# Graph attention on one core: adj in whole tiles, contiguous 32x32 transposes on VectorE, moves inside SBUF

**Profiler page.** The page is one execution under the profiler, slowest core; times in us unless marked ns, Lnnn a source line. Parts: engine busy times, 40 slices in busy tenths (PEclk is TensorE's granted clock), DMA queues, the critical chain, the costliest instruction groups (busy, mean ns, idle before and its releaser), DMA issues.

```text
span 717.2 us, 7435 instructions
## 1 busy us (share of the span) xinstructions
PE 633.8 (88%) x2325; PEld 352.1 (49%) x2325; DVE 673.1 (94%) x1392; ACT 531.2 (74%) x422; POOL 182.6 (25%) x206
## 2 busy tenths in 40 slices
PE   4388897999879999799989999799997999979998
PEld 3244443555435554455444554355544554445554
DVE  3699999999989999999998999999999999999995
ACT  4377778678787778867788678876788777786772
POOL 0045311441224420343204441144311442000020
PEclk9699999999989999999998999999999999999999
DMA  8999989999999985999959999799879998967101
GB/s 242 253 283 276 235 245 280 245 228 184 287 287 243 247 269 130 284 223 257 276 174 270 226 220 243 213 253 242 258 149 268 257 231 273 261 157 138 59 1 58
DMA packets 180600, 160.00 MB, mean 223 GB/s; under 512 B 6992, under 2 KB 138192, under 8 KB 179664
## 3 DMA queue, kind: packets, MB, share of 16 engines
q1 hardware_dynamic: 180560, 159.52, 90.3%
HBM read 151.06 MB, written 8.45 MB: 222 GB/s over the span
## 4 chain that ended last, share of the span: by engine, by line
DVE 60%; PE 20%; issue 14%; ACT 3%; SPq 2%; DMA 1%; DVEq 0%; ACTq 0%
DVE block L324 26%; DVE sq_t L333 22%; PE yT_ps L413 14%; PE at_ps L404 4%; DVE xn L341 4%; DVE out_sb L355 2%; DVE part_max L324 2%; ACT block L273 2%; SPq L174 1%; DMA adj_sq<-in_adj_dram 1%; DVE z_inv L338 1%; PE side_ps L419 1%; DVE neg_max L379 1%; DVE f_new L349 1%; ACT block L300 0%
## 5 line engine op out<-in xcount | busy, mean ns | idle before, releaser
L413 PE MATMUL yT_ps<-block,xn 128*128 128x512 f32 x1024 | 494.2, 606 | 28.2 <-ACT yT_sb L280 27.9
L300 ACT ACTIVATE block<-block,neg_max 128x2048 f32<-128x2048 f32 x128 | 256.6, 2005 | 166.9 <-DVE neg_max L379 166.9
L333 DVE STREAM_TRANSPOSE sq_t<-adj_sq 128x1024 f32<-128x1024 f32 x128 | 275.6, 2153 | 9.5 <-DMA adj_sq<-in_adj_dram 9.5
L413 PEld LDWEIGHTS yT_ps<-block,xn 128*128 128x128 f32 x1024 | 181.6, 197 | 159.1 <-issue 156.2
L273 ACT ACTIVATE block<-f_all,f_new 128x2048 f32<-128x2048 f32 x128 | 254.5, 1989 | 1.0 <-DVE f_new L362 1.0
L404 PEld LDWEIGHTS at_ps<-ident,adj_pe 128*128 128x128 f32 x1024 | 158.6, 205 | 165.4 <-DVE part_max L324 83.4
L404 PE MATMUL at_ps<-ident,adj_pe 128*128 128x128 f32 x1024 | 173.0, 294 | 36.4 <-DVE part_max L324 34.9
L324 DVE CUSTOM_DVE_ANT_0 block<-at_ps,block 128x512 f32<-128x512 f32 x256 | 168.8, 707 | 9.0 <-PE at_ps L404 8.9
L324 DVE CUSTOM_DVE_ANT_0 block<-sq_t,block 128x1024 f32<-128x1024 f32 x128 | 158.0, 1234 | 0.0
L238 POOL TENSOR_TENSOR products<-x_in,wa_rows 128x512 f32<-128x512 f32 x56 | 71.9, 1283 | 322.2 <-DVE part_max L324 253.8
L253 POOL TENSOR_TENSOR out_sb<-x_in,bias_sb 128x512 f32<-128x512 f32 x32 | 42.2, 1321 | 180.9 <-DVE part_max L324 142.9
(11 more groups left out here) (23 smaller groups left out, 44.4 us busy)
## 6 DMA issues: line engine op xcount, KB each, us to landing
adj_pe<-in_adj_dram SPq DMA_DIRECT2D x32, 2048.0 KB, 11.7
adj_sq<-in_adj_dram SPq DMA_DIRECT2D x128, 512.0 KB, 12.2
x_in<-in_x_dram SPq DMA_DIRECT2D x8, 1024.0 KB, 5.9
f_all<-f_dram SPq DMA_DIRECT2D x7, 1024.0 KB, 4.9
out_dram<-out_sb SPq DMA_DIRECT2D x7, 1024.0 KB, 10.4
bias_sb<-in_L_gnn_bias_dram SPq DMA_DIRECT2D x1, 1024.0 KB, 10.3
out_dram<-out_sb SPq DMA_DIRECT2D x4, 256.0 KB, 2.0
f_dram<-f_new SPq DMA_DIRECT2D x7, 8.0 KB, 8.1
```

What stands on the lines that cost most here:

```text
L300: act.activation(E, E, ACT.Exp, bias=neg_max[:, k % 4:k % 4 + 1], scale=1.0, accum_out=z_sum[:, k % 4:k % 4 + 1]).then_inc(exp_done, 1)
L333: dve.transpose(sq_t[:].rearrange("p (c a) -> p c a", a=SQ), square[:, m]).then_inc(sq_made, 1)
L413: pe.matmul(yT_ps[:, c, :], xn[:, k % (LAG + 1), :], block[:, k % BLOCK_BUFS, cols(c)], start=(n == 0), stop=(n == BLOCKS - 1)).then_inc(m ...
```

**Old kernel.**

- median of three runs: 719.51 us
- the profiled execution: 718.95 us, its span 717.2 us
- VectorE (DVE) busy: 673.1 us, 94% of the span
- TensorE matmul (PE) busy: 633.8 us, 88%
- ScalarE (ACT) busy: 531.2 us, 74%
- GpSimd (POOL) busy: 182.6 us, 25%
- DMA queue of SyncE: 159.52 MB, packets' time 90.3% of 16 engines' span
- adj for TensorE: 32 loads of 2048 KB, median 11.7 us from issue to landing
- adj for the squares: 128 loads of 512 KB, median 12.2 us
- chain that ended last: DVE 60%, PE 20%, issue 14%

**Computes.**

```python
h = jnp.einsum('bnf,fo->bno', input, W)
f1 = h @ a1
f2 = h @ a2
e = f1 + jnp.swapaxes(f2, 1, 2)
e = jnp.where(e >= 0, e, 0.2 * e)
attention = jax.nn.softmax(adj * e, axis=1)
out = jnp.einsum('bij,bjo->bio', attention, h) + bias + input
```

**Change tried.** All of adj is now loaded as whole tiles of 128 rows with runs of 512 columns (2 KB), in two buffers in place of three. A block has 128 contiguous columns. VectorE transposes its 32x32 squares from contiguous runs of 32 elements, four blocks ahead in place of one, into a staging tile `sq_from`. For each pair of blocks SyncE then issues 16 transfers within SBUF, from quadrant q to quadrant g of `sq_to`, each 32 partitions with pieces of 256 elements (1 KB). The multiply reads `sq_to`. GpSimd in place of VectorE computes xn. The rows of x, out and bias now travel as runs of 128 elements (512 B). The f1 vector of the next batch is transposed on TensorE and stored and spread by ScalarE's DMA queue in place of SyncE's.

```diff
-UNIT_BUFS = 3
+UNIT_BUFS = 2
+PAIR = 2
+PAIR_BUFS = 2
+AHEAD = 4
...
-    adj_by_square = adj.rearrange("b (c r) (s q j) -> b s q r c j", r=SQ, q=QUADS, j=P)
-    x_rows = x.rearrange("b (s p m) f -> b p s (m f)", p=P, m=PER_UNIT)
-    out_rows = out.rearrange("b (s p m) f -> b p s (m f)", p=P, m=PER_UNIT)
-    bias_rows = bias.rearrange("(s p m) f -> p s (m f)", p=P, m=PER_UNIT)
-
-    f1_dram = nc.dram_tensor("f1_dram", [UNITS, CHUNK], F32).ap()
+    x_rows = x.rearrange("b (r p) f -> b p r f", p=P)
+    out_rows = out.rearrange("b (r p) f -> b p r f", p=P)
+    bias_rows = bias.rearrange("(r p) f -> p r f", p=P)
...
         adj_pe = sb("adj_pe", [P, UNIT_BUFS, PE_TILES, CHUNK])
-        adj_sq = sb("adj_sq", [P, UNIT_BUFS, SQUARES, P])
-        sq_t = sb("sq_t", [P, SQ_ROWS])
+        adj_sq = sb("adj_sq", [P, UNIT_BUFS, SQ_TILES, CHUNK])
+        sq_from = sb("sq_from", [P, PAIR_BUFS, PAIR, QUADS, SQ_RUN])
+        sq_to = sb("sq_to", [P, PAIR_BUFS, PAIR, QUADS, SQ_RUN])
...
-            def load_unit(u):
-                b, s, slot = u // UNITS, u % UNITS, u % UNIT_BUFS
-                consumed = PER_UNIT * (u - UNIT_BUFS + 1)
-                wait(sp, at_made, PE_CHUNKS * consumed)
-                sp.dma_start(adj_pe[:, slot], adj_by_tile[b, s, :, 0:PE_TILES]).then_inc(pe_landed[slot], 16)
-                wait(sp, sq_made, consumed)
-                for q in (0, 2, 1, 3):
-                    sp.dma_start(adj_sq[quad(q), slot], adj_by_square[b, s, q, :, PE_ROWS // SQ:]
-                                 ).then_inc(sq_landed[slot], 16)
+            def load_squares(u):
+                slot = u % UNIT_BUFS
+                wait(sp, sq_made, PER_UNIT * (u - UNIT_BUFS + 1))
+                sp.dma_start(adj_sq[:, slot], adj_by_tile[u // UNITS, u % UNITS, :, PE_TILES:]
+                             ).then_inc(sq_landed[slot], 16)
+
+            def load_tiles(u):
+                slot = u % UNIT_BUFS
+                wait(sp, at_made, PE_CHUNKS * PER_UNIT * (u - UNIT_BUFS + 1))
+                sp.dma_start(adj_pe[:, slot], adj_by_tile[u // UNITS, u % UNITS, :, 0:PE_TILES]
+                             ).then_inc(pe_landed[slot], 16)
+
+            def move_squares(i):
+
+                slot = i % PAIR_BUFS
+                sp.wait_ge(sq_made, PAIR * (i + 1))
+                wait(sp, s_done, PARTS * PAIR * (i - PAIR_BUFS + 1))
+                for turn in range(QUADS):
+                    for q in (0, 2, 1, 3):
+                        g = (q + turn) % QUADS
+                        sp.dma_start(sq_to[quad(g), slot, :, q, :], sq_from[quad(q), slot, :, g, :]
+                                     ).then_inc(sq_moved[slot], 16)
 
             def load_x(b):
 
                 wait(sp, xn_done, BLOCKS * (b - 1))
                 wait(sp, x_added, CHUNKS * (b - 1))
-                sp.dma_start(by_unit(x_in[:, b % 2]), x_rows[b]).then_inc(x_landed[b % 2], 16)
-
-            def spread_f1(b):
-                sp.wait_ge(sums_done, 2 * b - 1)
-                wait(sp, f1_spread, 16 * (b - 1))
-                sp.dma_start(f1_dram.rearrange("s (p m) -> p s m", m=PER_UNIT),
-                             f_new[:, b % 2, 0, :].rearrange("p (s m) -> p s m", m=PER_UNIT)).then_inc(f1_stored, 16)
-                sp.wait_ge(f1_stored, 16 * b)
-                wait(sp, leaky_done, BLOCKS * (b - 1))
-                sp.dma_start(f1_all[:, b % 2, :].rearrange("p (o i) -> p o i", o=1),
-                             f1_dram.rearrange("(o s) c -> o (s c)", o=1).partition_broadcast(P)
-                             ).then_inc(f1_spread, 16)
+                sp.dma_start(x_in[:, b % 2], x_rows[b]).then_inc(x_landed[b % 2], 16)
...
+            load_squares(0)
+            load_tiles(0)
+            load_squares(1)
+            move_squares(0)
+            move_squares(1)
+            load_tiles(1)
             for u in range(ALL_UNITS):
                 b, s = u // UNITS, u % UNITS
-                if s == 2 and b >= 1 and b + 1 < B:
+                if u + 2 < ALL_UNITS:
+                    load_squares(u + 2)
+                if s == 0 and b + 1 < B:
                     load_x(b + 1)
-                if s == 1 and b >= 1:
-                    spread_f1(b)
-                load_unit(u)
                 if u == 1:
-                    load_x(1)
-                if u == 2:
-                    sp.dma_start(by_unit(bias_sb[:]), bias_rows).then_inc(bias_landed, 16)
-                if s == 0 and b >= 2:
-                    store_out(b - 2)
-            store_out(B - 2)
+                    sp.dma_start(bias_sb[:], bias_rows).then_inc(bias_landed, 16)
+                if s == 2 and b > 0:
+                    store_out(b - 1)
+                if 2 * u + 2 < PAIRS:
+                    move_squares(2 * u + 2)
+                if u + 2 < ALL_UNITS:
+                    load_tiles(u + 2)
+                if 2 * u + 3 < PAIRS:
+                    move_squares(2 * u + 3)
...
+            def normalise(k):
+                b, n = k // BLOCKS, k % BLOCKS
+                pool.wait_ge(inv_done, k + 1)
+                wait(pool, mm_done, CHUNKS * (k - LAG))
+                pool.tensor_tensor(xn[:, k % (LAG + 1), :], x_in[:, b % 2, n, :],
+                                   z_inv[:, k % 4:k % 4 + 1].broadcast_to([P, F]), ALU.mult).then_inc(xn_done, 1)
+
+            pool.wait_ge(x_landed[0], 16)
             for k in range(TOTAL):
                 b, n = k // BLOCKS, k % BLOCKS
+                if k > 0:
+                    normalise(k - 1)
...
-                    dve.wait_ge(sq_made, k + 1)
-                    at, where = sq_t[:], slice(PE_ROWS, N)
+                    i = k // PAIR
+                    dve.wait_ge(sq_moved[i % PAIR_BUFS], 16 * MOVES * (i // PAIR_BUFS + 1))
+                    at = sq_to[:, i % PAIR_BUFS, k % PAIR].rearrange("p q i -> p (q i)")
+                    where = slice(PE_ROWS, N)
...
             def transpose_squares(k):
-                u, m = k // PER_UNIT, k % PER_UNIT
+                u, m, i = k // PER_UNIT, k % PER_UNIT, k // PAIR
                 slot = u % UNIT_BUFS
                 if m == 0:
-                    dve.wait_ge(sq_landed[slot], 16 * QUADS * (u // UNIT_BUFS + 1))
-                square = adj_sq[:, slot].rearrange("p c (a m) -> p m c a", m=PER_UNIT)
-                dve.transpose(sq_t[:].rearrange("p (c a) -> p c a", a=SQ), square[:, m]).then_inc(sq_made, 1)
-
-            def normalise(k):
-                b, n = k // BLOCKS, k % BLOCKS
+                    dve.wait_ge(sq_landed[slot], 16 * (u // UNIT_BUFS + 1))
+                if k % PAIR == 0:
+
+                    wait(dve, sq_moved[i % PAIR_BUFS], 16 * MOVES * (i // PAIR_BUFS))
+                tile = adj_sq[:, slot].rearrange("p t (m g a) -> p m g t a", m=PER_UNIT, a=SQ)
+                dve.transpose(sq_from[:, i % PAIR_BUFS, k % PAIR].rearrange("p g (t r) -> p g t r", r=SQ), tile[:, m]
+                              ).then_inc(sq_made, 1)
+
+            def invert(k):
                 dve.wait_ge(exp_done, k + 1)
+                wait(dve, xn_done, k - 3)
                 dve.reciprocal(z_inv[:, k % 4:k % 4 + 1], z_sum[:, k % 4:k % 4 + 1]).then_inc(inv_done, 1)
-                dve.wait_ge(inv_done, k + 1)
-                wait(dve, mm_done, CHUNKS * (k - LAG))
-                dve.tensor_scalar(xn[:, k % (LAG + 1), :], x_in[:, b % 2, n, :], z_inv[:, k % 4:k % 4 + 1], None,
-                                  ALU.mult).then_inc(xn_done, 1)
...
-                if k + 1 < TOTAL:
-                    transpose_squares(k + 1)
-            normalise(TOTAL - 1)
+                if k + AHEAD < TOTAL:
+                    transpose_squares(k + AHEAD)
...
-                    tile = adj_pe[:, slot, c * PER_CHUNK + r, :].rearrange("p (i m) -> p m i", m=PER_UNIT)
-                    last = pe.transpose(at_ps[:, at % AT_BANKS, r * P:(r + 1) * P], tile[:, m], ident[:])
+                    last = pe.transpose(at_ps[:, at % AT_BANKS, r * P:(r + 1) * P],
+                                        adj_pe[:, slot, c * PER_CHUNK + r, m * P:(m + 1) * P], ident[:])
```

More of the change, by code:

```diff
@@ L52, in gat_kernel @@
     SQ_ROWS = N - PE_ROWS
-    SQUARES = SQ_ROWS // SQ
+    SQ_TILES = SQ_ROWS // P
+    SQ_RUN = SQ_ROWS // QUADS
+    PAIRS = TOTAL // PAIR
+    MOVES = QUADS * QUADS
     PARTS = PE_CHUNKS + 1
@@ L58, in gat_kernel @@
     RESIDUAL_STEPS = [step + 2 for step in O_STEPS]
-    DOT_STEPS = [2, 3, 4, 5, 6, 7, 8, 9]
-    SUM_STEPS = [6, 10]
-    ADD_STEPS = [10, 11, 12, 13]
+    DOT_STEPS = [3, 4, 5, 6, 7, 8, 9, 10]
+    SUM_STEPS = [7, 11]
+    ROWS_STEP = 8
+    STORE_F1_STEP = 9
+    SPREAD_F1_STEP = 11
+    ADD_STEPS = [12, 13, 14, 15]
     FOLDED = F // 4
     adj_by_tile = adj.rearrange("b (t p) (s c) -> b s p t c", p=P, c=CHUNK)
-    adj_by_square = adj.rearrange("b (c r) (s q j) -> b s q r c j", r=SQ, q=QUADS, j=P)
-    x_rows = x.rearrange("b (s p m) f -> b p s (m f)", p=P, m=PER_UNIT)
-    out_rows = out.rearrange("b (s p m) f -> b p s (m f)", p=P, m=PER_UNIT)
```

(100 more changed lines are left out.)

12 lines of the change are left out of this document (6 added, 6 removed).

**Predicted.** The prediction took DMA to become the limit: adj 340 us, moves 216, x, out and bias 77 and f1 18 make 651 us, and ends and gaps bring it to some 695 us, range 650 to 775.

**Outcome.** New time over old: 1.2117, so slower.

The kernel after takes 872.11 us (median of four runs, 871.21 to 873.22) against 720.05 us before in the same comparison: 1.2117 times as long, with a 95% interval of 1.2093 to 1.2142. The forecast of 695 us, 650 to 775, is missed by far, and on the wrong side.

What follows compares the result with a forecast made beforehand.

Steps and rivals of the forecast that it cites:

- the issue as a gap: SyncE's move issues at 0.39 us each, about 6.3 us for 16 a pair, counted as gaps around the transfers.
- ends and gaps: Time added to 651 us of DMA transfers to reach some 695 us, with SyncE's issues among the gaps.
- The sum of bytes: DMA transfers: adj 340 us, moves 216, x, out and bias 77, f1 18; 651 us, against about 540 before.
- the 310 GB/s of the sum: Rate assumed for the moves' 1 KB pieces inside SBUF, from fixed time plus time per byte at two measured rates.
- the moves' term: DMA time for 67 MB of moves inside SBUF at about 310 GB/s: 216 us of the 651 us.
- The way to a slower kernel: Moves over 32 partitions held to about 220 GB/s: moves 305 us, transfers 740, kernel near 770; slower had chance 0.36.

**Why the prediction was wrong.**

**The main cause.** The kernel takes 872.11 us because SyncE issues 1024 small transfers between quadrants from one queue, and each takes that queue 0.60 us and 0.04 us to the next, 655 us in all. 16 of them are some 10.3 us for a pair of blocks; behind a transfer of x, out or bias in pieces of 512 bytes they are 16 to 19 us, 93 us more in all. SyncE issues without a pause and sets the pace; VectorE stands idle 259 us before the multiplies of moved squares. Two pairs of kernels show it. With narrow transfers and half the bytes, going from 16 to 8 transfers a pair took the kernel from 854.95 to 675.96 us. With transfers over 128 partitions and all the bytes, 16 a pair took 874.44 us and 4 took 674.39 us. Halving the bytes at 16 transfers took only 17 us off.

**The step that failed: the issue as a gap.** The prediction read a cost of 0.39 us from one issued load, made it 6.3 us for 16 moves a pair, and put that among "ends and gaps" worth 44 us in all. Both halves were wrong. The size: 0.60 us, and 0.04 us between. A load issued after a pause took 0.37 us in the kernel without moves, but 0.59 us between moves; one isolated issue does not price a dense series of them. The trace of the kernel before already says so: the 0.39 us lie near the least of 32 such issues, and the issues of the squares' loads took a median of 2.8 us (ns min/median/max):

```profile
L171 SPq DMA_DIRECT2D adj_pe<-in_adj_dram x32: 384/507/3042, 2.6 to 639.2; - x32
L174 SPq DMA_DIRECT2D adj_sq<-in_adj_dram x128: 311/2796/6752, 3.1 to 647.0; - x128
```

The place: a series of 1024 issues is serial work of an engine, and has to be summed up like that of any other. Even 0.39 us gives 16 x 0.39 x 64 = 399 us; with 0.64 us it is 655 us, which lies above VectorE's 544 us and the 598 us that TensorE is busy without the moves, before the 93 us behind x, out and bias are added. The prediction had the count in its hands and never set it beside the other engines' busy times.

**The sum of bytes did not decide.** The prediction held that 651 us of transfers would be the limit, near 695 us. That fits wide transfers: the same bytes in four of them a pair took 674.39 us, at a mean of 339 GB/s; without any moves the kernel took 630.84 us. The bytes moved in that form cost 44 us, not 241 us; the other 198 us (872.11 less 674.39) come with how they are cut. For the transfers of 32 partitions that the change makes, the 310 GB/s of the sum was too high as well: four of them a pair ran at 189 to 202 GB/s. At 195 GB/s the moves' term would be 344 us in place of 216, an estimate from these rows.

**The way to a slower kernel was a real limit, but not the one that held.** The prediction's rival was that transfers of 32 partitions run at about 220 GB/s and bring the kernel near 770 us. Such a limit exists, and it is worse than the rival had it: with four narrow transfers of 256 KB a pair in place of 16 the moves ran at 189 and 202 GB/s and the kernel took 879.15 us, so that fewer issues alone gain nothing at this width with all the bytes. But it is not what held the measured kernel. Sixteen transfers a pair over 128 partitions took just as long (874.44 us), and while the measured kernel waited the DMA carried 90 to 107 GB/s, which is 65.5 KB in 0.64 us. The Trainium skill's page "Perfetto Trace Analysis", section "What 'DMA-bound' means", names the issuing engine's track, solid with DMA slices, as a limit of its own beside the DMA engines; SyncE's track here is such a one. Its section "DMA Optimizations" says that balancing over the engines that can issue may help; here, with half of the issues on ScalarE, the kernel took 889.76 us, because ScalarE had 527.7 us of work of its own, paid 0.62 us for each issue and computed nothing during six of every eight.

**What was right.** The transposes of contiguous runs cost 1236 ns in place of 2153 ns (1150 was forecast), and VectorE's work is 543.8 us, 4.25 us a block where 4.0 was forecast. Taken alone, without the moves, the change makes the kernel faster by 86 us and TensorE its limit (598.3 of 628.9 us), a little better than the 640 to 650 us forecast for that limit. How these 86 us divide among the transposes, xn and the loads is not shown; no run undid one part alone.

**Part of the clock.** The waits leave TensorE idle, and the granted clock falls to its 1.2 GHz level after them (0.57 and 0.50 in the stretches from 426 to 430 us, with TensorE idle since 424). Its mean is 0.884, against 0.969 before and 1.0 without moves. This is a consequence of the waits; a matmul grew from a mean of 606 to 640 ns.

**What stays open.** Why an issue takes 0.37 us after a pause and 0.59 us in a series was not found; moving the f1 transfers off ScalarE's queue left it at 0.597 us. Nor was it found why the first move behind x, out or bias takes 6.3 to 8.5 us. The kernels with fewer or wide transfers leave part of the exchange out. A correct exchange with 8 transfers a pair and all the bytes was not tried; by the 879.15 us of four narrow ones, its width would probably hold it.

**What to carry to other kernels.**

Count the transfers that each queue issues and multiply by what an issue costs in a dense series (0.64 us here, for transfers of 32 to 64 KB), before anything is said of bandwidth; set that sum beside the busy times of the engines. Then ask what limit stands next: here it was the width of 32 partitions, and fewer transfers alone did not help. A staging step that is cut into many small transfers (here 16 a pair of blocks, one from each quadrant to each) is a cost by count, and the page shows it as SPq in the chain, not as busy time. Where a large idle time is put down to a DMA that lands 4 us after its issue, look at when it was issued.

**What the runs showed of the hardware that was not expected.**

- In a series, an issue costs the same for 32 KB in 32 pieces (591 ns), 64 KB in 64 pieces (597 ns), and 64 KB over 128 partitions in pieces of 512 bytes (602 ns), and 623 ns when ScalarE issues it. Outside these sizes it differs: two stores of f1 of 4 KB each took ScalarE 0.29 and 0.30 us, one behind the other; narrow moves of 256 KB took SyncE a median of 1.22 us, with a DMA share over 1; and the loads of 512 KB in pieces of 512 bytes took it a median of 2.8 us before the change.
- In a series of eight issues on ScalarE the exponential ahead of them ran on beside the first two; its next computation started only behind the last (404.79 us, 0.05 us after it).
- Transfers from one quadrant to another in 256 KB ran at 189 to 202 GB/s with a DMA share over 1, half of what loads over 128 partitions reached (395 and 399 GB/s before).
- GpSimd's xn has a minimum and median of 398 and 400 ns in the kernel after, but a median of 1300 ns in the kernel without moves, where VectorE is busy 87% of the time; it stayed off the critical path there (2% of the chain is GpSimd).
- VectorE's transpose of 32x32 squares of float32 takes 1.21 ns an element per partition from contiguous runs of 32, and 2.10 ns from every fourth element.
